# First stage of a four-layer transformer chain: root of the mean squares by Ln, Exp and one Newton step, turning shared by GpSimd and VectorE, spread matrices in six pieces, tables loaded by name

## The diff under test

- `qk_rms`: ScalarE computes ln(mean + eps) and exp(-0.5 ln), and VectorE adds one Newton step; before, VectorE made a start value from the bits and took three Newton steps. ScalarE loads a table set with both functions after the last square.
- The turning of the k rows stays with GpSimd; of the q rows, VectorE makes two of the four products and one of the two sums.
- `build` becomes six stages of two copies, placed between other stages; `hT` of the second token pair is done by VectorE; statistics of the second pair come ahead of the first norm.
- `mods` is split by layer, into the accumulator bank `o_acc`; `gates` go to the `st` banks, ScalarE copies them out and GpSimd adds their bias later. `gates` of layers 2 and 3, which stood behind `split` on TensorE, now stand before it, and `mods` of layers 2 and 3 behind it.
- The load of `pos` is issued behind `wqkv`. Table sets are loaded by name where the function next needed is in another set, without the one-column instructions that did this; the set with Exp for the scores is named at point 31, between the spreads of k.

```diff
...
 START_AT = [
-    (('condition',), 0), (('stats', 0), 0), (('norm', 0, 0, 0), 2), (('stats', 1), 4), (('modcol',), 4),
-    (('hT', 0, 0, 0), 4), (('norm', 1, 0, 0), 6), (('hT', 1, 0, 0), 6), (('angles',), 8), (('sines',), 10),
-    (('qk_rows', 0), 10), (('qk_rows', 1), 12), (('qk_scale', 0), 12), (('rope', 0), 12), (('qk_scale', 1), 14),
-    (('rope', 1), 14), (('qk_rms',), 14), (('qk_unit', 0), 14), (('qk_unit', 1), 14), (('gates', 0), 14),
-    (('gates', 1), 19), (('mods',), 15), (('build',), 16), (('exp_table',), 15), (('split', 0, 0), 16),
-    (('split', 1, 0), 16), (('mid', 0, 0), 18), (('mid', 1, 0), 18), (('evacuate',), 31), (('v', 0, 0), 52),
-    (('zeros', 1), 8), (('gated', 0), 80), (('bias', 0, 0, 0), 89), (('bias', 1, 0, 0), 84), (('gated', 1), 84),
+    (('condition',), 0), (('stats', 0), 0), (('stats', 1), 1), (('norm', 0, 0, 0), 2), (('hT', 0, 0, 0), 3),
+    (('norm', 1, 0, 0), 3), (('modcol',), 4), (('hT', 1, 0, 0), 5), (('angles',), 6), (('build', 'k', 0), 6),
+    (('qk_rows', 0), 7), (('qk_weight', 0), 7), (('sines',), 8), (('build', 'k', 1), 8), (('qk_rows', 1), 9), (('gates', 0), 9),
+    (('qk_sum', 0), 9), (('rope', 0), 9), (('build', 'k', 2), 10), (('qk_weight', 1), 11),
+    (('qk_sum', 1), 12), (('mods', 0), 10), (('mods', 1), 11), (('rope', 1), 13), (('qk_rms',), 14),
+    (('build', 'q', 0), 15), (('gates', 1), 15), (('build', 'q', 1), 15), (('build', 'q', 2), 15), (('edge',), 14),
+    (('qk_unit', 0), 16), (('turn', 1), 17), (('qk_unit', 1), 17), (('split', 0, 0), 17), (('gate', 0), 17),
+    (('split', 1, 0), 18), (('mods', 2), 18), (('mid', 0, 0), 19), (('mods', 3), 20), (('mid', 1, 0), 20), (('gate', 1), 21),
+    (('evacuate',), 31), (('v', 0, 0), 52), (('exp_table',), 31),
+    (('zeros', 1), 6), (('gated', 0), 80), (('bias', 0, 0, 0), 89), (('bias', 1, 0, 0), 84), (('gated', 1), 84),
     (('gated', 2), 84), (('gated', 3), 84),
...
+        def turned_by_vector(m, l, w):
+
+            return (m, l, w) == (1, 0, 0)
...
             sp.dma_start(cond[:, :], t_in["cond"]).then_inc(ld_cond, 16)
-            sp.dma_start(pos[:, :].rearrange("p (t c) -> p t c", c=3),
-                         t_in["pos"].rearrange("(t p) c -> p t c", p=128)).then_inc(ld_pos, 16)
...
             sp.dma_start(wqkv[0][:, :, :], t_in["wqkv0"].rearrange("p (c f) -> p c f", f=D)).then_inc(ld_qkv[0], 16)
+            sp.dma_start(pos[:, :].rearrange("p (t c) -> p t c", c=3),
+                         t_in["pos"].rearrange("(t p) c -> p t c", p=128)).then_inc(ld_pos, 16)
...
+                g0 = (GATE_ROW0 + 2 * l) * D
+                pool.tensor_tensor(gates[:, l, :, :].rearrange("p w f -> p (w f)"), gates[:, l, :, :].rearrange("p w f -> p (w f)"),
+                                   row[:, g0:g0 + 2 * D], ALU.add).then_inc(gated_step, 1)
+                pool.wait_ge(gated_step, l + 1)
...
                     pool.tensor_tensor(ec, even, cw, ALU.mult)
-                    pool.tensor_tensor(os, odd, sw, ALU.mult)
-                    pool.tensor_tensor(es, even, sw, ALU.mult)
-                    pool.tensor_tensor(oc, odd, cw, ALU.mult).then_inc(rope_step, 1)
-                    pool.wait_ge(rope_step, i + 1)
-                    pool.tensor_tensor(even, ec, os, ALU.subtract)
-                    pool.tensor_tensor(odd, es, oc, ALU.add).then_inc(turned_ready, 1)
...
+                    else:
+                        pool.tensor_tensor(os, odd, sw, ALU.mult).then_inc(rope_step, 1)
+                        pool.wait_ge(rope_step, 2)
+                        pool.wait_ge(half_turned, 1)
+                        pool.tensor_tensor(even, ec, os, ALU.subtract).then_inc(turned_ready, 1)
...
+            def table(name):
+
+                if loaded[0] != name:
+                    nc.scalar.preload_act_table_set(name)
+                    loaded[0] = name
...
+                    table("exp_and_others")
...
+                    side, part = s[1:]
+                    here = [i for i, w in enumerate(K_SLOTS if side == "k" else Q_SLOTS) if w == part]
+                    step = here[1] - here[0] if len(here) > 1 else 1
+                    for e in range(2):
+                        a = SLOT0[e] + here[0]
+                        into = lay[side][:, part, :, :].rearrange("k p (u d) -> k u p d", d=HD)
+                        into = into[:, a:a + step * (len(here) - 1) + 1:step, :, :]
+                        head = ident16[:, HALF * e:HALF * e + HALF].rearrange("k (a d p) -> k a p d", a=1, p=PLACES)
+                        last = nc.scalar.activation(into, head.to_broadcast([128, len(here), PLACES, HD]), ACT.Copy)
...
+                elif s[0] == "gate":
+
+                    i = s[1]
+                    act.wait_ge(gates_full, i + 1)
+                    nc.scalar.activation(gates[:, 2 * i:2 * i + 2, :, :].rearrange("p l w f -> p (l w f)"), st[i][:, :],
+                                         ACT.Copy).then_inc(gates_ready, 1)
+                elif s[0] == "qk_rms":
+
+                    act.wait_ge(sums_ready, 2)
+                    act.wait_ge(consts_ready, 1)
+                    nc.scalar.activation(newton[:, :], ss[:, :], ACT.Ln, bias=eps0[:, :], scale=1.0 / HD).then_inc(log_ready, 1)
+                    act.wait_ge(log_ready, 1)
+                    nc.scalar.activation(qk_rs[:, :], newton[:, :], ACT.Exp, scale=-0.5).then_inc(root_ready, 1)
...
+                    if s[1] == 1:
+                        table("natural_log_exp_and_others")
...
+                found = (o_acc if first else smax[0])[:, 2 * first:2 * end]
+                nc.vector.tensor_tensor(mod[:, :, :, :].rearrange(flat)[:, 2 * first:2 * end], found,
                                         col[:, MODB0 + 2 * first:MODB0 + 2 * end], ALU.add).then_inc(mod_step, 1)
...
-                    dve.wait_ge(ld_row, 16)
-                    for i in range(2):
-                        dve.wait_ge(gates_full, i + 1)
-                        g0 = (GATE_ROW0 + 4 * i) * D
-                        nc.vector.tensor_tensor(gates[:, 2 * i:2 * i + 2, :, :].rearrange("p l w f -> p (l w f)"), smax[1 + i][:, :],
-                                                row[:, g0:g0 + 4 * D], ALU.add).then_inc(gates_ready, 1)
-                    dve.wait_ge(mods_full, 2)
+                    dve.wait_ge(mods_full, 1 + LAYERS)
                     modulations(1, 2 * LAYERS, 2)
...
+                elif s[0] == "hT" and turned_by_vector(*s[1:]):
+
+                    m, l, w = s[1:]
+                    n = 128 * CHAINS[m][1]
+                    wait_full(dve, *s)
+                    dve.wait_ge(mod_ready, 1)
+                    nc.vector.tensor_scalar(hT[m][:, 0:n], bank(*s)[:, 0:n], mod_scale[:, l, w:w + 1], mod_shift[:, l, w:w + 1],
+                                            ALU.mult, ALU.add).then_inc(free(*s), 1)
...
                     sq = squares[i][:, :].rearrange("p (t d h) -> p t h d", d=HD, h=H)
                     nc.vector.tensor_reduce(ss[:, TT * H * i:TT * H * i + TT * H].rearrange("p (c h) -> p c h", h=H), sq,
-                                            AX.X, ALU.add).then_inc(free("qk_rows", i), 1)
+                                            AX.X, ALU.add).then_inc(sums_ready, 1)
+                    dve.wait_ge(sums_ready, i + 1)
+                    nc.vector.tensor_scalar(half_ms[:, TT * H * i:TT * H * i + TT * H], ss[:, TT * H * i:TT * H * i + TT * H],
+                                            0.5 / HD, 0.5 * EPS[0], ALU.mult, ALU.add).then_inc(free("qk_rows", i), 1)
+                elif s[0] == "rope" and s[1] == 1:
+
+                    dve.wait_ge(sines_ready, 1)
+                    dve.wait_ge(weighted, 2)
+                    even, odd, cw, sw, _, _, es, oc = turning(1)
+                    nc.vector.tensor_tensor(es, even, sw, ALU.mult)
+                    nc.vector.tensor_tensor(oc, odd, cw, ALU.mult).then_inc(half_turned, 1)
+                elif s[0] == "turn":
+
+                    dve.wait_ge(half_turned, 1)
+                    dve.wait_ge(rope_step, 2)
+                    _, odd, _, _, _, _, es, oc = turning(1)
+                    link(nc.vector.tensor_tensor(odd, es, oc, ALU.add))
                 elif s[0] == "qk_rms":
 
+                    dve.wait_ge(root_ready, 1)
                     for i in range(2):
                         wait_taken(dve, "qk_rows", i)
-
-                    link(nc.vector.tensor_scalar(ss[:, :], ss[:, :], 0.5 / HD, 0.5 * EPS[0], ALU.mult, ALU.add))
-                    link(nc.vector.tensor_scalar(qk_rs[:, :].bitcast(i32), ss[:, :].bitcast(i32), -0.5, float(0x5F3759DF - 0x400000),
-                                                 ALU.mult, ALU.add))
-                    for _ in range(NEWTON_STEPS):
-                        link(nc.vector.tensor_tensor(newton[:, :], qk_rs[:, :], qk_rs[:, :], ALU.mult))
-                        link(nc.vector.tensor_tensor(newton[:, :], newton[:, :], ss[:, :], ALU.mult))
```

(95 more changed lines are left out.)

## What the kernel has to compute

```python
mod = (c @ ada_w.T + ada_b)[:, None, :]          # layer 0; layers 1 to 3 use silu(c)
sh_msa, sc_msa, g_msa, sh_mlp, sc_mlp, g_mlp = jnp.split(mod, 6, axis=-1)
h = modulate(rmsnorm(x, norm1_w), sh_msa, sc_msa)
qkv = (h @ qkv_w.T).reshape(B, N, 3, H, D)       # B, N, H, D = 2, 512, 16, 8
q, k, v = (qkv[:, :, 0], qkv[:, :, 1], qkv[:, :, 2])
q = rmsnorm(q, q_norm_w)                         # q * rsqrt(mean(q*q) + 1e-6) * w, over the 8 of a head
k = rmsnorm(k, k_norm_w)
q_r, k_r = apply_rope3d(q[..., :ROPE_DIM], k[..., :ROPE_DIM], positions)   # 6 of the 8
...
scores = jnp.einsum('bnhd,bmhd->bhnm', q, k) * scale
attn = jax.nn.softmax(scores, axis=-1)
```

## Baseline

| what | value |
|---|---|
| median of 3 runs (lowest, highest) | 231.53 us (231.02, 231.75) |
| the profiled execution's own time | 231.34 us |
| its span on the slowest core | 229.6 us (cores 227.5 to 229.6) |
| busy over the span | PE 85%, PEld 56%, DVE 63%, ACT 62%, POOL 20% |
| chain of waits over the span | PE 60%, DVE 14%, ACT 10%, issue 7%, DMA 5% |
| mean granted TensorE clock, 0 to 40 us | 0.87 |
| table loads on ScalarE | 9 of 1.28 us, 3 of them before 16 us |
| last three `wada` tables | issued from 5.7 us on, 10.3 to 11.2 us from issue to landing |
| first score matmul (`smax`) | 31.47 us |

### Its profile

The page is one execution under the profiler, slowest core; times in us unless marked ns, Lnnn a source line. Parts: engine busy times, 40 slices in busy tenths (PEclk is TensorE's granted clock), DMA queues, the critical chain, the costliest instruction groups (busy, mean ns, idle before and its releaser), DMA issues.

```text
span 229.6 us, 6050 instructions; the slowest of 8 cores (227.5 to 229.6 us)
## 1 busy us (share of the span) xinstructions
PE 194.7 (85%) x2291; PEld 129.1 (56%) x2291; DVE 144.7 (63%) x458; ACT 142.1 (62%) x290; POOL 46.6 (20%) x95
## 2 busy tenths in 40 slices
PE   0669998999998998995997898999978889987773
PEld 0569643665665664673765565557547574534552
DVE  3779749989989784356689855980624539701231
ACT  5664574887886667654344766679864541796241
POOL 6266000454401012001041220240422100000121
PEclk9995599999999999999589999999999979999999
DMA  4999531000000000000000000000000000000000
GB/s 80 59 390 294 166 80 27 4 4 2 4 4 3 1 6 3 0 3 0 1 4 1 0 4 5 4 1 4 3 0 0 3 0 0 3 1 3 0 1 11
DMA packets 7246, 6.76 MB, mean 29 GB/s; under 512 B 1757, under 2 KB 6194, under 8 KB 7218
## 3 DMA queue, kind: packets, MB, share of 16 engines
q1 hardware_dynamic: 7218, 6.38, 11.0%
HBM read 5.67 MB, written 0.07 MB: 25 GB/s over the span
## 4 chain that ended last, share of the span: by engine, by line
PE 60%; DVE 14%; ACT 10%; issue 7%; DMA 5%; SPq 2%; POOL 1%; DVEq 0%; ACTq 0%
PE o_acc L1217 12%; PE spare L1337 8%; PE smax L1158 7%; PE st L1197 6%; DVE nmax L954 6%; DMA wada<-in_wada 5%; PE st L1257 4%; PE spare L1348 3%; ACT probs L724 3%; PE spare L1384 3%; PE spare L1140 3%; PE spare L1264 2%; PE smax L1235 2%; PE st L1192 2%; PE spare L1284 1%
## 5 line engine op out<-in xcount | busy, mean ns | idle before, releaser
L724 ACT ACTIVATE probs<-st 128x512 f32<-128x512 f32 x120 | 65.4, 593 | 12.5 <-PE st L1197 9.3
L954 DVE TENSOR_REDUCE nmax<-smax 128x1 f32<-128x512 f32 x80 | 49.5, 681 | 6.3 <-PE smax L1158 6.1
L1158 PE MATMUL smax<-kx,qx 64*128 64x512 bf16 (+3 forms) x144 | 37.5, 354 | 4.5 <-DVE nmax L951 2.9
L1217 PE MATMUL o_acc<-probs,vx 128*9 128x128 f32 x960 | 38.3, 274 | 0.4 <-POOL probs L700 0.4
L1197 PE MATMUL st<-qx,kx 64*128 64x128 bf16 x416 | 32.2, 220 | 1.5 <-ACT probs L724 0.9
L951 DVE CUSTOM_DVE_ANT_0 seen<-smax,causal 128x128 f32<-128x128 f32 (+3 forms) x64 | 28.3, 486 | 7.2 <-PE smax L1158 7.1
L669 POOL TENSOR_TENSOR rstd<-ve,minus_half 128x1 f32<-128x1 f32 (+1 forms) x17 | 10.5, 615 | 92.7 <-DVE ve L915 77.4
L1197 PEld LDWEIGHTS st<-qx,kx 64*128 64x128 bf16 x416 | 20.7, 95 | 9.3 <-ACT probs L724 5.6
L1217 PEld LDWEIGHTS o_acc<-probs,vx 128*9 128x9 f32 x960 | 19.5, 89 | 10.3 <-issue 2.8
L1158 PEld LDWEIGHTS smax<-kx,qx 64*128 64x128 bf16 x144 | 11.0, 93 | 21.8 <-issue 8.0
L1257 PE MATMUL st<-lay_k,ident 128*128 128x256 bf16 x129 | 20.1, 280 | 0.3 <-ACT probs L724 0.3
(11 more groups left out here) (140 smaller groups left out, 285.8 us busy)
## 6 DMA issues: line engine op xcount, KB each, us to landing
wada<-in_wada SPq DMA_DIRECT2D x3, 384.0 KB, 10.8
row<-in_row_vecs SPq DMA_DIRECT2D x1, 896.0 KB, 10.4
wqkv<-in_wqkv SPq DMA_DIRECT2D x3, 192.0 KB, 9.0
qx<-parts SPq DMA_DIRECT2D x12, 48.0 KB
wup<-in_wup SPq DMA_DIRECT2D x2, 256.0 KB, 6.3
wdown<-in_wdown SPq DMA_DIRECT2D x2, 256.0 KB, 7.8
wup<-in_wup SPq DMA_DIRECT2D x1, 341.0 KB
x<-in_x SPq DMA_DIRECT2D x2, 128.0 KB, 3.3
```

What stands on the lines that cost most here:

```text
L724: nc.scalar.activation(probs[:, v % PROB_SLOTS, :], st[v % ST_BANKS][:, :], ACT.Exp, scale=SCALE).then_inc(exp_done, 1)
L954: nc.vector.tensor_reduce(found, smax[i % MAX_BANKS][:, 0:w], AX.X, ALU.max, negate=True).then_inc(smax_free, 1)
L1158: mm(smax[i % MAX_BANKS][:, 0:n], qx[l % 2][rows_, h % PLACES, q_slice(j)], kx[l % 2][rows_, k_place(l, h), 0:n], start=True, stop=True).t ...
L1217: last = mm(o_acc[VW * r:VW * r + HD + 1, 128 * g:128 * g + 128], vx[l % 2][:, H * kt + R * g + r, :], probs[:, v % PROB_SLOTS, 128 * r:12 ...
```

## A guess before measuring

Bound up to the first score matmul at 31.47 us: TensorE's queue and VectorE's chain, ending together. Spreads 2.2 us earlier, less 0.5 clock and 0.6 load, give 1.1 us, perhaps 0.2 more: 230.2 us, range 228.4 to 231.9 us.

## Measured

New time over old: 1.0137, so slower.

The changed kernel took 234.91 us (median; 233.37 to 236.56) against 231.48 us before; the ratio is 1.0137, with a 95% interval of 1.0095 to 1.0179. It is slower by 1.4%, and outside the range that was forecast. The four executions of the changed kernel lie in two pairs, 233.4 and 233.5 us, and 236.3 and 236.6 us; the profile is of the longest.

The account below looks back on a forecast made before the run.

Parts of the forecast that it names:

- booked 0.6 us: Extra 1.28 us table load between ScalarE's copies of the k spreads: costs 0.6 us, as half may hide behind slow matmuls.
- the transposes would start 2.5 us earlier: TensorE before the spreads: transposes start about 2.5 us earlier than at 22.72 us, after the gates of layers 2 and 3.
- the last table of modulation weights: Last wada table lands near 19.2 us; gates of layers 2 and 3 end near 20.0 us, and transposes wait for them.
- the spreads 2.2 us earlier: After transposes and modulations on TensorE: spreads should start about 2.2 us earlier.
- 0.5 us lost to the clock: Spreads that start earlier run more of their length at the low clock level, put at 0.5 us.
- 1.1 us earlier at the first score matmul: Sum at the end of the front: 2.2 - 0.5 - 0.6 = 1.1 us earlier, which passes through.
- 1.56 us of modulations for 1.71 us of gates: Between transposes and spreads: 8 modulation matmuls, 8 x 5.47 / 28 = 1.56 us, stand where 1.71 us of gates stood.
- the "x28" of the kernel before: TensorE before the transposes: 28 one-column modulation matmuls hold it until 22.72 us; 5.47 us was divided by 28.
- The prediction's own way to a slower kernel: Load whole in the spreads, clock 0.50 through them: 1.3 and 1.5 us against 2.2; later dip makes 232.3 us; slower 0.12.
- That a shift of the front passes through to the end: Behind the first score matmul work order is nearly the same, so the gain passes through, perhaps 0.2 us more.
- the forecast was 18.5 us: Without two Newton steps VectorE should have the scaled k rows near 18.5 us, estimated from row durations.
- That TensorE's queue and VectorE's chain ended together in the kernel before: Before the transposes: modulations hold TensorE until 22.72 us; Newton steps delay the scaling by the root to 21.48 us.

## Review

### Why the prediction was wrong

The prediction was 230.2 us, 1.3 us less than before; measured were 234.9 us, 3.4 us more.

**The main cause is the load of the table set with Exp, placed between the copies of the k spreads.** It takes 1.28 us on ScalarE, TensorE's two spread banks are full by then, and the second half of the q spreads and the first score matmul wait for the copy behind it. With this load alone moved to where ScalarE was idle, the changed kernel took 231.7 us, a ratio of 1.0017 instead of 1.0137; with this load alone put at that place in the kernel before, that kernel took 232.8 us, a ratio of 1.0044, with its first score matmul 1.3 us later. So the load by itself is shown to cost 1.0 us of the 3.4 us on the slowest core; taken out of the changed kernel it took 3.2 us with it, and how it comes to cost the rest there is open (see below on the cores' spread). The prediction saw the load and booked 0.6 us, half its length, because slow matmuls should hide the rest. That term was mis-sized: the step from q spreads to score matmul grew from 1.6 us to 2.6 us in the changed kernel and to 2.8 or 2.9 us in three other runs with the load there, so it cost 0.9 to 1.2 us, and even where the spreads ran at 1.2 GHz (core 6) the wait stood in the chain. The bank pair allows one copy of slack, not a load and a copy.

The Trainium skill ("ScalarE: Activation LUTs", What ACT_TABLE_LOAD costs) puts a switch of the set at 1283 ns for the load and about 1380 ns of drain. The trace agrees on the load and not on the drain here: the copy before it ended at 31.74 us, the load ran from 31.75 to 33.03 us, and the next copy began at 33.05 us.

**The step that failed first, and by most: that the transposes would start 2.5 us earlier, held up only by the last table of modulation weights, and the spreads 2.2 us earlier.** The prediction's sum was 2.2 us won at the first spread, 0.5 us lost to the clock and 0.6 us to the load, so 1.1 us earlier at the first score matmul. In the mean of the cores the first spread came only 0.43 us earlier, the k spreads lost 1.05 us and the load's interval 0.93 us, so 1.55 us later. (The 2.2 us was also not what its parts give: 2.5 us, and 1.56 us of modulations for 1.71 us of gates, make 2.65 us; no figure was given for what holds back the rest.)

The transposes started 1.4 us earlier in the mean of the cores, and 0.55 us on the slowest (22.03 against 22.58 us). The last table of weights was not what ended the wait (it was issued at 7.7 us and at most 11.5 us under way, and its gates came at 20.2 us): on the slowest core TensorE waited for an earlier table until 16.70 us and then worked without a gap through 1.22 us of gates, 2.35 us of modulations of layers 0 and 1, and 1.92 us of gates. Most of the error was in counting: one fp32 matmul call makes two rows in the trace, so the "x28" of the kernel before are 14 calls. Taken as 28 calls, each looked half as long, and the six calls of layers 0 and 1 looked like 1.2 us (6 x 5.47 / 28) instead of 2.35 us. The rest is that the same gates ran slower than before, 1.22 us for four rows against 0.71 us and 1.92 us for eight against 1.71 us.

**The same count hid a second term.** The eight modulation calls put between transposes and spreads were booked at 1.56 us, as 8 of 28; they are 16 rows, and lasted 3.20 us at 1.2 GHz and about 1.8 us at 2.4 GHz, where gates of 1.7 us had stood. The interval between transposes and first spread grew from 3.5 to 4.5 us. Yet this costs little by itself: with the load moved early, leaving these matmuls out moved the first score matmul by 0.3 us and the time by nothing that can be told (1.0007, with an interval of 0.9974 to 1.0040, against 1.0017). The spreads then wait for the cut into three parts, which ends at 25.6 us in the mean with these matmuls left out and at 25.2 us with them.

**The clock took more than the 0.5 us that was booked.** The k spreads took 1.05 us longer in the mean (first spread to q spread 4.6 against 3.6 us), as more of them ran at 1.2 GHz. The prediction's own way to a slower kernel named both, the load whole in the spreads and the clock at 0.50 through them, but set them against a gain of 2.2 us and so came to 232.3 us, still 2.6 us too low. On the slowest core the granted clock was 0.50 from 18 to 30 us; before, it was back at 1.00 by 28 us. The Trainium skill ("TensorE: Matmul & The Clock Gate", Wait — 56ns, not 53.3ns?) has 426.7 ns for a 512-column matmul at 1.2 GHz; this trace agrees with 431 ns (3.88 us for nine).

**That a shift of the front passes through to the end holds for the mean of the cores where it can be tested, but the metric is the slowest of eight.** With the load alone moved in the kernel before, the first score matmul came 1.3 us later and the mean span of all cores rose by 1.4 us (228.5 to 229.9 us). In the changed kernel the mean span over its four executions is also 229.9 us, so in the mean of the cores the load alone is enough to give the whole loss, as far as four executions can tell. In the profiled execution, the longest, it is 231.0 us: 1.55 us from the front and 0.9 us from what follows. The slowest core's span rose twice as much as the mean, from 230.0 us (23 executions) to 232.8 us (four), because the cores' spans spread twice as far (standard deviation 2.1 us against 1.1 us). With the load moved away this deviation was 1.4 us, and with the load put into the kernel before 0.8 us, so the load alone does not make the spread; what does is not settled. In the profiled execution there were low stretches of about 3.4 us near 132 us or 187 us: five of eight cores had one against two before, and the cores with them took 198.3 to 199.4 us from the first score matmul to the end, the three without 196.7 to 197.3 us. With the load early and the modulations of layers 2 and 3 left out, six cores had one near 130 us and took 198.4 to 199.1 us, the two without 197.3 us. What makes a core fall into one was not isolated.

**The gain of the Newton steps was real, but it did not reach the score matmul.** On the slowest core VectorE had the scaled k rows at 19.8 us instead of after 22 us (the forecast was 18.5 us), but TensorE came to them only at 22.0 us. That TensorE's queue and VectorE's chain ended together in the kernel before is true of the slowest core; on four of its eight cores TensorE stood idle for 0.7 to 1.9 us until VectorE had scaled the rows, as here on core 4:

```profile
21.71 1.97 PE L1314 MATMUL spare<-ident,squares 128*128 128x128 f32 x8 [1.88 <-DVE squares L1068]
```

With TensorE's order of before put back into the changed kernel, no core waited there any more, and yet all starts up to the q spreads fell within 0.2 us of those of the kernel before: the same 24 rows of modulations took 5.26 us on seven of eight cores, against 3.7 to 5.3 us before. The low stretches began at 15.5 to 17 us instead of 16 to 18 us; why is not shown. With the load out of the way, what is left of the change is a tie: ratio 1.0017 with an interval that touches no change. There the transposes started 2.0 us earlier than before, of which 0.85 us went to slower k spreads and 0.35 us to the steps around them, and the remaining 0.75 us at the first score matmul of one profiled execution, the shortest of ten, does not show in the mean span of all executions (228.2 against 228.1 us).

### What to carry to other kernels

A load of a ScalarE table set costs by its place: put it where the engine waits for another, and never between copies that free a pair of PSUM banks. Two sets that both hold Exp are still two sets, so going through the first for Ln costs a second load, and it has to be booked somewhere idle. Before counting a term from a row of the trace, divide its count by the calls in the source; and where the slowest of eight cores is the metric, look at the spread of the cores as well as their mean.

### What the runs showed of the hardware

- An fp32 matmul call (other than a transpose) stands in the trace as two rows. A row with one column took 213 ns (3.41 us for 16) while the other matmuls ran at the low clock and 115 ns (1.84 us for 16) at the high one, so at the low clock a matmul of one column costs nearly as much as one of 128 columns (256 ns, from 8 rows in 2.05 us in the same timeline).
- The granted clock of a core can be missing from the record. Core 5 of the changed kernel shows 1.00 up to 110 us, but its chain has nine spread matmuls in 3.88 us, 431 ns each, the same as core 6 at 0.50:

```profile
26.93 3.88 PE spare L1400 x9
```

```profile
26.00:30.00 4.00, 4.00 (x13) 1.91 (x13) 1.18 (x5) 1.50 (x3) 0.00 (x0) 1.00 0.24 67
```

- Sixteen one-column rows placed among the maxima, where TensorE partly waits for VectorE, were followed by a low stretch on all eight cores, and 2.8 us were lost behind the first score matmul. With the load early as well, the six cores with such a stretch took 2.3 to 3.6 us longer from there to the end than the two without. Other places for these matmuls were not tried.
